# Delta rule on one core: the small products of the 16-row and 32-row block joins loop over matrices outside and over diagonal tiles inside

## What was changed

In the four functions the two loops change places. Before, all 16 matrices were done at one diagonal tile position before the next position; after, each matrix is done at all its positions (four in the 16-row joins, two in the 32-row joins) before the next matrix. In the 16-row joins each half is now 8 matrices at four positions, where it was 16 matrices at two positions. The products, their operands and destinations, the waits and the semaphore steps are the same.

```diff
@@ merge16(i, par, half)
-            for r in (2 * half, 2 * half + 1):
-                q = slice(32 * r, 32 * r + 32)
-                for m in range(NQ):
+            for m in range(half * NQ // 2, (half + 1) * NQ // 2):
+                for r in range(4):
+                    q = slice(32 * r, 32 * r + 32)
                     last = mm(ps[q, 5, 32 * m:32 * m + 32], LTq[q, par, m, q], T16[q, m, :], start=True, stop=True)
@@ merge32(i, par)
-            for r in range(2):
-                q1, q2 = slice(64 * r, 64 * r + 32), slice(64 * r + 32, 64 * r + 64)
-                for m in range(NQ):
+            for m in range(NQ):
+                for r in range(2):
+                    q1, q2 = slice(64 * r, 64 * r + 32), slice(64 * r + 32, 64 * r + 64)
                     last = mm(ps[q2, 6, 32 * m:32 * m + 32], LTq[q1, par, m, q2], T32[q1, m, :], start=True, stop=True)
```

## The computation

```python
def step(S, inp):
    qt, kt, vt, at, bt = inp
    ot = jnp.einsum('bhd,bhde->bhe', qt, S)
    ot = ot + D_param[None, :, None] * jnp.sum(qt * kt, -1, keepdims=True) * vt
    kS = jnp.einsum('bhd,bhde->bhe', kt, S)
    at_ = at[..., None, None]
    bt_ = bt[..., None, None]
    S_new = at_ * (S - bt_ * kt[..., :, None] * kS[..., None, :]) + bt_ * kt[..., :, None] * vt[..., None, :]
    return (S_new, ot)
```

## The kernel as it stood

| what | before |
|---|---|
| median of 3 runs | 4289.51 us (4289.12 to 4318.97) |
| span of the profiled execution | 4294.0 us |
| TensorE matmuls busy | 3923.3 us (91%), 31336 records |
| VectorE busy | 2875.9 us (67%) |
| ScalarE busy | 1872.3 us (44%) |
| GpSimd busy | 1584.3 us (37%) |
| share of the chain that ended last, TensorE | 41% |
| the same, VectorE | 8% |
| the same, L1947 and L1959 (joins of 16 rows) | 3% each |
| the same, L1969 and L1985 (joins of 32 rows) | 1% each |

### Its profile

The page is one execution under the profiler, slowest core; times in us unless marked ns, Lnnn a source line. Parts: engine busy times, 40 slices in busy tenths (PEclk is TensorE's granted clock), DMA queues, the critical chain, the costliest instruction groups (busy, mean ns, idle before and its releaser), DMA issues.

```text
span 4294.0 us, 88915 instructions
## 1 busy us (share of the span) xinstructions
PE 3923.3 (91%) x31336; PEld 2650.1 (62%) x31336; DVE 2875.9 (67%) x6250; ACT 1872.3 (44%) x3972; POOL 1584.3 (37%) x1422
## 2 busy tenths in 40 slices
PE   5999999999999999669999998998999989989987
PEld 4555555555555555337776776766767767767675
DVE  3666666666666666388886776877867868878751
ACT  2444444444444444245553544545545535445431
POOL 2111111111111111045664564655645655646542
PEclk9999999999999999889999898998988999989975
DMA  2000000000000000211111111112111111111110
GB/s 105 1 16 1 16 1 16 1 16 1 16 1 16 1 16 1 68 25 33 20 32 40 32 20 37 32 20 47 25 46 21 33 37 27 28 37 32 20 39 6
DMA packets 299139, 105.72 MB, mean 25 GB/s; under 512 B 273264, under 2 KB 286832, under 8 KB 297840
## 3 DMA queue, kind: packets, MB, share of 16 engines
q1 hardware_dynamic: 298624, 99.24, 9.8%
HBM read 73.78 MB, written 25.95 MB: 23 GB/s over the span
## 4 chain that ended last, share of the span: by engine, by line
PE 41%; DVE 8%; issue 4%; ACT 3%; POOL 2%; DMA 0%; SPq 0%; DVEq 0%; POOLq 0%; ACTq 0%
PE d_ps L1858 6%; PE d_ps L2037 3%; PE d_ps L1959 3%; PE d_ps L2052 3%; PE d_ps L1947 3%; PE d_ps L1932 3%; PE d_ps L1836 3%; DVE d_acc L1522 3%; PE d_ps L2071 3%; PE d_ps L1894 2%; PE d_ps L1985 1%; PE d_ps L1911 1%; PE d_ps L1903 1%; PE d_ps L1969 1%; PE d_ps L1873 1%
## 5 line engine op out<-in xcount | busy, mean ns | idle before, releaser
L231 POOL TENSOR_TENSOR f_qk<-f_m 128x512 f32<-128x512 f32 x128 | 162.3, 1273 | 1394.0 <-DVE f_m L416 1394.0
L1522 DVE SCALAR_TENSOR_TENSOR d_acc<-d_ps,d_cw,d_acc 128x511 f32<-128x511 f32 (+2 forms) x576 | 425.3, 743 | 69.3 <-ACT d_acc L1292 54.1
L1858 PE MATMUL d_ps<-d_xnT,d_wqkv 128*128 128x512 f32 x768 | 397.1, 643 | 10.3 <-DVE d_acc L1522 10.3
L316 ACT ACTIVATE f_pr<-f_sm,f_nb,f_qsc 128x256 f32<-128x256 f32 (+1 forms) x512 | 289.2, 566 | 160.9 <-DVE f_nb L453 159.0
L715 PE MATMUL f_ps<-f_m,f_w 128*128 128x512 f32 (+1 forms) x768 | 338.0, 594 | 14.5 <-DVE f_m L497 14.5
L1292 ACT ACTIVATE d_acc<-d_ps,d_cw 128x512 f32<-128x512 f32 x192 | 148.3, 774 | 323.8 <-PE d_ps L1858 323.0
L1159 POOL TENSOR_TENSOR d_qk<-d_m 128x512 f32<-128x512 f32 x128 | 162.1, 1266 | 314.3 <-DVE d_m L1533 308.4
L447 DVE CUSTOM_DVE_ANT_0 f_sm<-f_ps,f_mask 128x256 f32<-128x256 f32 (+1 forms) x512 | 179.8, 387 | 135.2 <-PE f_ps L621 128.9
L1164 POOL TENSOR_TENSOR d_rn<-d_ss,d_mhalf 128x8 f32<-128x8 f32 x128 | 221.0, 1726 | 128.4 <-DVE d_ss L1543 125.1
L715 PEld LDWEIGHTS f_ps<-f_m,f_w 128*128 128x128 f32 (+1 forms) x768 | 134.1, 178 | 214.7 <-issue 210.9
L646 PE MATMUL f_ps<-f_v,f_pT 128*128 128x64 f32 x1792 | 237.0, 273 | 19.3 <-DVE f_pT L461 19.3
(11 more groups left out here) (211 smaller groups left out, 9353.7 us busy)
## 6 DMA issues: line engine op xcount, KB each, us to landing
d_wqkv<-in_dwqkv SPq DMA_DIRECT2D x33, 768.0 KB, 4.6
blocks_scratch<-d_LT SPq DMA_DIRECT2D x128, 64.0 KB, 2.0
d_T<-inverse_scratch SPq DMA_DIRECT2D x128, 64.0 KB, 2.1
f_xin<-in_x SPq DMA_DIRECT2D x9, 512.0 KB, 4.3
d_xnT<-xnT_scratch SPq DMA_DIRECT2D x9, 512.0 KB, 6.5
xnT_scratch<-f_xT SPq DMA_DIRECT2D x8, 512.0 KB, 3.4
gate_scratch<-f_gate SPq DMA_DIRECT2D x8, 512.0 KB, 2.9
d_xnG<-xnT_scratch SPq DMA_DIRECT2D x8, 512.0 KB, 5.6
```

Of the source, the lines that this page charges most:

```text
L316: nc.scalar.activation(pr[:, u % AHEAD, j, k0:], sm[:, u % AHEAD, j, k0:], ACT.Exp, bias=nb[:, u % AHEAD, j:j + 1], scale=qsc[:, 0, w, h:h ...
L1522: V.scalar_tensor_tensor(out=a[:, k:], in0=ps[:, CV_BANK[n], 0:T - k], scalar=cw[:, X, s * CT + t, TAPS - 1 - k:TAPS - k], in1=a[:, k:], o ...
L1858: last = mm(ps[:, CV_BANK[n], :], wqkv[:, X, k, t * P:(t + 1) * P], xnT[:, k, :], start=k == 0, stop=k == KC - 1)
```

## On the chip

Faster: a run takes 2.3% less time than it did.

| what | before | after |
|---|---|---|
| median of 4 runs | 4289.32 us | 4189.42 us (4179.32 to 4200.37) |
| ratio, 95% interval | | 0.9766 (0.9734 to 0.9797) |
| span of the profiled execution | 4294.0 us | 4177.5 us |
| TensorE matmuls busy | 3923.3 us (91%) | 3670.4 us (88%) |
| VectorE busy | 2875.9 us | 2875.0 us |

The kernel is faster by 2.3%, 100 us. The predicted range held the time, but the gain is twice the 50 us that were forecast. The two profiled spans differ by 116.5 us; in both, the instructions stand in the same order on every engine but for the swapped products.

A forecast was written before the change was run, and what follows sets the result against it. It took TensorE, gapless in the 32 tails, as the bound, with VectorE nearly as full. Of about 140 us saved in the joins, VectorE's waits let 50 through: 4289.5 - 50 = 4240 us, between 4170 and 4305 us.

The forecast's parts named there:

- neighbours at different positions run beside each other: In the joins, one tile's weight load and matmul can run beside another's at a different row and column position.
- the cap on what reaches the end: VectorE's largest wait for the joins, 45.1 us over 1900, about 54 over the 2290 of the delta rule; 50 us taken.
- The first term of the sum: TensorE's four join lines: a third off their busy time, so about 140 of the 422 us.
- a floor on how fast small records can be issued: For join records of only 32 columns, issue may set a floor, so less than nearly twofold was expected: a third off.
- a pair of lines of 256 columns: Two TensorE lines: 0.287 us a record with 128 rows, 0.147 us with 64 rows at two row positions, nearly twofold.
- most of the saving doesn't reach the end: Most of about 140 us of TensorE stays hidden, since VectorE has only 0.93 us of slack in 15 us.
- VectorE's fullness is what holds them: In the tails of all 32 turns VectorE is nearly as full as TensorE, 14.07 of 15.00 us in one stretch.
- The way I had named for a slower kernel: Joins: lost overlap of next weight load, records a fifth longer, 84 us, some 45 on the chain, 4335 us; chance 0.10.

## Afterwards

### Why the prediction was right in kind and half the size

The main cause: records of TensorE that follow each other at different 32x32 positions of the array overlap far more than records at one position. The four lines of the joins (two products each of the 16-row and of the 32-row joins) took 422 us of TensorE before and 182 after, 240 us less. Of these, 100 us reached the end, nearly all in two turns of every four, those whose tails also have the output projection or the gates of the next sequence. There the tail followed TensorE's work, and VectorE had time to spare; the other two of every four, called plain turns here, became hardly shorter.

- That neighbours at different positions run beside each other was right, and it is shown: with two positions in turn a record of the 16-row joins takes 18.9 ns of TensorE's busy time, with four 11.8, where one position took 34.0. Rows of the array need not differ: with all products on rows 0 to 31 and four column positions the first product of the joins took 48.4 us in all, as in the changed kernel. The Trainium skill ("TensorE: Matmul & The Clock Gate", Part 3, packing small matmuls) says that small matmuls at different tile positions run concurrently, which the trace bears out. The Trainium skill says there, too, that a weight load overlaps a running matmul only when the row groups differ; the run on four column positions, all on one row group, lost nothing, so here the measurement decides.
- The step that failed is the cap on what reaches the end. I read VectorE as nearly as full as TensorE, 14.07 us of 15.00 in one stretch, took that for all 32 tails, and let through only VectorE's wait for the joins: 45.1 us in 1900, about 54 us over the delta rule, and so 50. But that stretch lies in a plain turn. With the output projection VectorE was busy 31.78 us of a tail of 58.54, with the gates 34.72 of 46.83. So the tails with the output projection, which I had named, could give back all of the 7.5 us that were freed in each turn, and those turns went from 82.6 to 74.4 us; the turns with the gates, which I had not counted, went from 81.7 to 76.1 us. These two kinds are about half of all turns. The wait that was to be the cap fell by 24 us only, and 100 us reached the end.
- The first term of the sum was mis-sized too, though it didn't set the 50 us, since the cap stood below it. I took "a third off, so about 140 of the 422 us", out of caution about a floor on how fast small records can be issued; 240 us went. No such floor was met: with four positions about two thirds of the lines' busy time went (278 to 101 us), with two positions 43% (144 to 81 us). I had read a pair of lines of 256 columns, 0.287 us a record over all 128 rows against 0.147 us at two row positions in turn; taken as it stood, that twofold would have priced the two-position joins about right, 64 records in 1.13 against 2.04 us, and the four-position joins should have been priced above it. The Trainium skill ("TensorE: Matmul & The Clock Gate", Part 2, Back-to-back issue gap) gives a floor of about 25 ns between small matmuls, by which, as an estimate, a burst of 64 could not have gone below 1.6 us; the trace shows 0.68 us.
- That most of the saving doesn't reach the end was right: 100 of 240 us, 42%, where I had 50 of 140, 36%. That the two shares are so near is chance, since my 50 came from the cap and not from a share.
- A part of the gain in the turns with the gates is the clock's. Their tails took 46.8 us at a granted clock of 0.85 and 44.2 us at 0.92 in the kernel before, and 39.8 us at 0.96 in the changed one. By the first two, as an estimate, some 2.6 us of the tail go with the clock; no run holds the clock and changes the products alone.
- The plain turns stayed, 66.1 to 65.5 us. That they would give little was right; that VectorE's fullness is what holds them was not borne out. In the kernel before, cutting 3 us of VectorE's work from each tail (six products of 0.75 us made 0.25 us long) changed nothing (ratio 1.0029, 1.0002 to 1.0056). In the changed kernel the same cut gave about 23 us, and these turns stayed at 65 us; fetching the blocks of the substitution ahead of the tail gave 11 us, which is within the noise, and both 31 us. In one such tail, with the cut, TensorE idled 7.8 and VectorE 4.7 of 35.2 us. A chain that passes from VectorE through transfers, ScalarE, TensorE and GpSimd is what the trace shows there; which link sets it wasn't settled.
- In the plain turns the clock went the other way. In all twelve plain tails of six cycles of four turns TensorE's granted clock was 1.00 in the kernel before, the 2.4 GHz level throughout; in the changed kernel it was 1.00 in two, and 0.87 to 0.95 in the others, so a part of those ran at 1.2 GHz, after waits of TensorE for VectorE that weren't there before. The two at 1.00 took 35.3 us, so the lower clock cost single tails up to 3.3 us. Two tails at a lower clock of the changed kernel (length, busy TensorE, weight loads, VectorE, ScalarE, GpSimd, clock, transfers):

```profile
2965.20:3001.80 36.60, 30.52 (x509) 19.49 (x509) 32.22 (x54) 19.16 (x31) 18.29 (x14) 0.91 0.18 40
3031.00:3069.57 38.57, 31.82 (x509) 20.45 (x509) 32.49 (x54) 19.28 (x31) 18.31 (x14) 0.87 0.18 34
```

And TensorE's timeline in the second of them:

```profile
3040.72 0.74 PE L1959 MATMUL d_ps<-d_Y,d_R 32*32 32x32 f32 x64 [2.45 <-DVE d_Y L1644]
...
3043.99 1.98 PE L1858 MATMUL d_ps<-d_xnT,d_wqkv 128*128 128x512 f32 x4
3048.07 1.20 PE L1969 MATMUL d_ps<-d_kbg,d_LT 32*32 32x32 f32 x64 [2.09 <-DVE d_kbg L1649]
...
3054.77 1.92 PE L1985 MATMUL d_ps<-d_R,d_Y 32*32 32x32 f32 x64
3056.62 3.77 PE L1858 MATMUL d_ps<-d_xnT,d_wqkv 128*128 128x512 f32 x4
```

After waits of 2.45 and 2.09 us four records of the same line take 3.77 us in place of 1.98, and a 32-row join 1.92 in place of 1.20. The mean clock of the whole run is no lower (0.940 before, 0.945 after): the tails with the gates ran at a higher one.
- The way I had named for a slower kernel, that a tile left after each product loses the overlap of its own next weight load, didn't occur: no line of the joins became slower.

### What to carry to other kernels

Where many small products stand in a row, let neighbours use different positions of the array, up to the four that were tried here: with one, two and four positions a 32x32 record cost 34, 19 and 12 ns of TensorE. Price the gain by stage: list the kinds of turns, and in each see not only how busy this engine is but how much time the next fullest engine has to spare. Here TensorE was busiest in the plain tails, 34.40 of 35.90 us, and the plain turns gave 0.6 us; VectorE stood at 32.51 us there, and no single engine was found to hold them once TensorE was freed. The turns in whose tails VectorE had 12 and 27 us to spare gave 5.6 and 8.2 us. A bound read in one stretch holds for that kind of turn alone. Look at the granted clock of each stage as well: the same change was followed by a lower clock in one kind of turn (1.00 to as little as 0.87) and a higher one in another (0.85 to 0.96).

### What the runs showed of the hardware that was not expected

Records of 32 columns with their own weight loads follow each other every 10.6 ns (0.68 us for 64) when four positions take turns, on four column positions as well as on four diagonal ones.

Small VectorE products of a substitution, 0.2 to 0.3 us long, took over 2 us where they met a GpSimd product of 1024 columns, and ended within 0.15 us of it. In the timeline of the kernel with early blocks and less VectorE work two of them met it:

```profile
2959.43 2.38 POOL L1202 TENSOR_TENSOR d_on<-d_on,d_onw 128x1024 f32<-128x1024 f32 x1
...
2959.83 2.04 DVE L1608 TENSOR_TENSOR d_pw<-d_LB,d_TB 128x36 f32<-128x36 f32 x1
...
2962.99 2.35 POOL L1207 TENSOR_TENSOR d_on<-d_on,d_gsb 128x1024 f32<-128x1024 f32 x1 [1.17 <-ACT d_on L1360]
...
2963.21 2.25 DVE L1621 TENSOR_TENSOR d_pw<-d_LB,d_TB 128x64 f32<-128x64 f32 x1
```

In the changed kernel's tail at 2965 us one did, 2.10 us, and the scaling of 4 columns ahead of them (`L1603`), 0.16 us elsewhere, took 1.25 us and ended with another GpSimd product. A small reduction inside the first GpSimd product shown above kept its 0.17 us. This rests on the timeline; no run took GpSimd's products away.
